# Decoder on one core, two layers as three overlapped parts: reduce layout in part C, loads and E's normalisation one step ahead, turns per kind of step

**Trace summary.** One profiled execution on the slowest core, in us unless ns is written; L12 is line 12 of the kernel. 1 busy time (PEld: TensorE's weight loads), 2 busy tenths in 40 slices (PEclk: granted clock), 3 DMA queues, 4 the chain that ended last, 5 costly groups with the idle time before them and its releaser, 6 DMA issues.

```text
span 6304.2 us, 84912 instructions
## 1 busy us (share of the span) xinstructions
PE 5248.4 (83%) x30880; PEld 3906.8 (62%) x30880; DVE 4718.6 (75%) x9756; ACT 2894.2 (46%) x6658; POOL 1455.0 (23%) x513
## 2 busy tenths in 40 slices
PE   5576987979898797989889798988979898797877
PEld 3454765657576565757656575765657576575545
DVE  3367887878788787877878787787878778786753
ACT  1333554535455453545545354554535455454433
POOL 2032222222122222212222221222222122222210
PEclk6777998989899898989999898998989899898989
DMA  1000000000000000000000000000000000000000
GB/s 38 7 1 13 1 1 15 1 15 1 15 1 1 15 1 15 1 15 1 1 15 1 15 1 15 1 1 15 1 15 1 15 1 1 15 1 8 1 8 2
DMA packets 76771, 45.11 MB, mean 7 GB/s; under 512 B 7306, under 2 KB 75892, under 8 KB 76276
## 3 DMA queue, kind: packets, MB, share of 16 engines
q1 hardware_dynamic: 76276, 38.76, 2.4%
HBM read 36.65 MB, written 2.10 MB: 6 GB/s over the span
## 4 chain that ended last, share of the span: by engine, by line
PE 51%; DVE 26%; issue 11%; ACT 6%; DMA 3%; POOL 2%; SPq 1%; DVEq 0%; POOLq 0%; ACTq 0%
PE ps L1674 9%; PE ps L1664 9%; PE ps L1654 4%; DVE area L1136 4%; PE ps L1396 3%; DVE area L1722 3%; PE ps L1070 3%; PE ps L698 3%; DVE area L1119 3%; PE ps L707 2%; PE ps L317 2%; PE ps L397 2%; DMA area<-in_ctx 2%; DVE area L1145 2%; PE ps L1062 2%
## 5 line engine op out<-in xcount | busy, mean ns | idle before, releaser
L1674 PE MATMUL ps<-kvT,area 128*128 128x512 f32 (+1 forms) x2048 | 1023.1, 582 | 157.9 <-DVE area L1722 151.7
L1664 PE MATMUL ps<-area 128*128 128x128 f32 (+1 forms) x7680 | 1023.0, 278 | 86.0 <-DVE area L1739 81.4
L1722 DVE CUSTOM_DVE_ANT_0 area<-ps,area 128x512 f32<-128x512 f32 (+1 forms) x1024 | 697.0, 681 | 464.5 <-PE ps L1674 459.5
L1664 PEld LDWEIGHTS ps<-area 128*128 128x128 f32 (+1 forms) x7680 | 938.1, 192 | 143.4 <-DVE area L1739 113.7
L1809 ACT ACTIVATE area<-ps 128x512 f32<-128x512 f32 (+1 forms) x1024 | 583.7, 570 | 813.2 <-PE ps L1654 812.8
L1253 POOL TENSOR_TENSOR area<-area 128x2048 f32<-128x2048 f32 x128 | 463.5, 3621 | 1134.9 <-DVE area L1185 817.5
L1654 PEld LDWEIGHTS ps<-ident,area 128*128 128x128 f32 (+1 forms) x3840 | 462.3, 143 | 386.2 <-issue 174.9
L1654 PE MATMUL ps<-ident,area 128*128 128x128 f32 (+1 forms) x3840 | 603.2, 277 | 43.6 <-ACT area L1801 39.4
L1518 POOL TENSOR_TENSOR area<-area 128x1024 f32<-128x1024 f32 x128 | 302.8, 2388 | 1078.6 <-DVE area L1468 583.4
L1265 POOL TENSOR_TENSOR area<-area 128x2048 f32<-128x2048 f32 x96 | 386.7, 4035 | 712.1 <-DVE area L1186 425.8
L1801 ACT ACTIVATE area<-area 128x1857 f32<-128x1857 f32 x256 | 471.7, 1842 | 171.7 <-DVE area L1727 171.2
(11 more groups left out here) (378 smaller groups left out, 9344.0 us busy)
## 6 DMA issues: line engine op xcount, KB each, us to landing
area<-in_ctx SPq DMA_DIRECT2D x32, 768.0 KB
e_mask<-in_mask_BxS_bf SPq DMA_DIRECT2D x16, 200.1 KB, 5.2
X<-in_x SPq DMA_DIRECT2D x16, 128.0 KB, 2.9
out<-X SPq DMA_DIRECT2D x16, 128.0 KB, 1.8
area<-in_ctx SPq DMA_DIRECT2D x32, 32.5 KB
kvT<-in_L_ffn_Wq SPq DMA_DIRECT2D x1, 512.0 KB
area<-in_L_ffn_Wk SPq DMA_DIRECT2D x1, 512.0 KB
f_we<-in_L_ffn_We SPq DMA_DIRECT2D x1, 512.0 KB
```

Of the source, the lines that this page charges most:

```text
L1664: m = pe.matmul(pf[:, 2, 0:P], SE.pT[g % E_RING][0:erows(t), t % 4, :], SE.kv[0:erows(t), t, :], start=t == 0, stop=t == ET - 1)
L1674: pe.matmul(pf[:, 0, 0:hi - lo], SE.q[:, h, P * i:P * i + P], kvT[0][:, lo:hi], start=True, stop=True)\
L1722: mark(v, "vector", v.tensor_tensor_reduce(out=z.s[n % 2][:, lo:hi], in0=pf[:, 0, 0:hi - lo], in1=z.neg[:, lo:hi], scale=1.0, scalar=z.mx[ ...
```

**Old kernel.**

- median of three runs: 6315.3 us (6296.9 to 6319.28)
- the profiled execution: 6305.96 us, span 6304.2 us
- PE busy: 5248.4 us (83%), 30880 matmuls
- DVE busy: 4718.6 us (75%)
- ACT busy: 2894.2 us (46%)
- POOL busy: 1455.0 us (23%)
- chain that ended last: PE 51%, DVE 26%, issue 11%, ACT 6%, DMA 3%, POOL 2%
- L1119, DVE reduce over e, 2048 elements, x128: 473.3 us, 2.7% of the chain
- L1136, DVE reduce over h, 2048 elements, x128: 473.0 us, 3.9% of the chain

**Task.**

```python
for b in range(16):                       # samples are independent
    x = norm(x + L0_attn(x))              # A: 16 heads, windowed attention with latents
    x = norm(x + L0_xattn(x, ctx))        # B: 3 iterations of slot attention and a GRU over 1601 rows
    x = norm(x + L0_ffn(x))               # C: mixture of experts attention, 16 heads, 8 experts, top 2
    x = norm(x + L1_attn(x))              # D: selective state space scan, 256 x 16 states
    x = norm(x + L1_xattn(x, norm(ctx)))  # E: 8 heads over 1601 context rows + 256 latents
    x = norm(x + L1_ffn(x))               # F: top-1 choice of 8 experts
# inside C, per token:
#   v[h, d]  = sum over e of mix[h, e] * pv[e, d]      h: 16, e: 8, d: 64
#   g[e, d]  = sum over h of pick[h, e] * att[h, d]
```

**Change tried.** In C the products and their inputs (the values, the attention output, the picked weights) are laid out so that the summed index is innermost; the last step of the pick is two instructions, one of which writes the weights in the new order. SyncE loads x and the context for part a near the end of the step before, and e's context during the step before, where GpSimd normalises it (`h_pool`) as part of the c work; the copy of the statistics for E is gone. Each kind of step has a list of turns of its own, and the last of the 14 steps with three parts is written out on its own (`last`), so that the loop runs 13 times.

```diff
--- before.py
+++ after.py
 TURNS = {
-    "tensor":
-        "c3 a2 c1 a2 c4 a1 c3 e2 a1 c1 e3 a1 e9 a1 e2 a1 e1 a1 e1 a1 e1 a1 e1 a1 e1 a1 e3 a1 e3 a1 e2 a1 "
...
-    "pool":
-        "e2 a2 c3 a2 c1 a1 c1 a1 c1 a1 c17",
+    "a": {
+        "tensor": "",
...
+    "ac": {
...
+        "pool": "h2 c2 a2 c3 a1 c1 a2 c2 a1 c1 a1 c14",
+    },
+    "ace": {
+        "tensor":
+            "e4 a2 e1 c2 e3 c2 e1 a2 c2 e5 c1 e2 c1 e1 c2 e1 c1 e1 c1 e1 a1 e1 a1 e3 a1 e4 c1 e4 a1 e2 a1 "
...
+        "pool": "c3 a2 c3 a2 c1 a1 c1 a2 c15 h2",
+    },
+    "last": {
...
+    "ce": {
...
+        "pool": "c23 h2",
+    },
...
@@
         res = [sb(f"res{u}", [P, TT, P]) for u in PARTS]
-        AREAS = (9900, 11200, 10680)
+        AREAS = (9900, 11400, 10680)
         area = [sb(f"area{u}", [P, n]) for u, n in enumerate(AREAS)]
...
@@
                 self.k = c(CP, S)
-                self.pv = c(TT, CE, CD)
+                self.pv = c(TT, CD, CE)
                 self.v = c(TT, 8, CD)
@@
                 self.rs = c(CH, TT)
+                self.w = c(TT, CE, CH)
                 early = Carve(u, c.at)
-                self.att = c(TT, CH, CD)
+                self.att = c(TT, CD, CH)
                 self.gate = early(TT, 2, CH, CE)
...
 
-                self.g = self.pv
+                self.g = self.pv.rearrange("p i d e -> p i (d e)").rearrange("p i (e d) -> p i e d", e=CE)
 
@@
             elif i == 11:
-                o = v.tensor_tensor(k1, k1, k2, ALU.add)
+                for k, to in ((1, z.w.rearrange("p i e h -> p i h e")), (0, z.k1[:, :, 0, :, :])):
+                    o = v.tensor_tensor(to, z.k1[:, :, k, :, :], z.k2[:, :, k, :, :], ALU.add)
+                    if k:
+                        mark(v, "vector", o, "C.pick_w")
             elif i in (0, 6):
@@
                 v.wait_ge(*at(f"C.o_p{4 * (j - 1) - 1}"))
-            mark(v, "vector", v.tensor_reduce(z.v[:, i, 4 * (j % 2):4 * (j % 2) + 4, :], z.e.rearrange("p (h e d) -> p h d e", h=4, e=CE), AX.X, ALU.add),
+            mark(v, "vector", v.tensor_reduce(z.v[:, i, 4 * (j % 2):4 * (j % 2) + 4, :], z.e.rearrange("p (h d e) -> p h d e", h=4, e=CE), AX.X, ALU.add),
                  f"C.v{m}")
@@
             v.wait_ge(*at(f"C.prodo{n}"))
-            mark(v, "vector", v.tensor_reduce(z.g[:, i, 2 * c:2 * c + 2, :], c_prod_o(n).rearrange("p (e h d) -> p e d h", e=2, h=CH), AX.X, ALU.add),
+            mark(v, "vector", v.tensor_reduce(z.g[:, i, 2 * c:2 * c + 2, :], c_prod_o(n).rearrange("p (e d h) -> p e d h", e=2, h=CH), AX.X, ALU.add),
                  f"C.g{n}")
@@
             i, c = n // 4, n % 4
-            step(v, "vector", v.tensor_tensor(c_prod_o(n).rearrange("p (e h d) -> p e h d", e=2, h=CH),
-                                              over(z.k1[:, i, 1, :, 2 * c:2 * c + 2].rearrange("p h e -> p e h").unsqueeze(3), [P, 2, CH, CD]),
-                                              over(z.att[:, i:i + 1, :, :], [P, 2, CH, CD]), ALU.mult), f"C.prodo{n}")
-
-        def c_vector(v, ahead):
+            step(v, "vector", v.tensor_tensor(c_prod_o(n).rearrange("p (e d h) -> p e d h", e=2, h=CH),
+                                              over(z.w[:, i, 2 * c:2 * c + 2, :].unsqueeze(2), [P, 2, CD, CH]),
+                                              over(z.att[:, i:i + 1, :, :], [P, 2, CD, CH]), ALU.mult), f"C.prodo{n}")
+
+        def c_vector(v):
             z = SC_
...
             mark(v, "vector", v.tensor_copy(X[1][:, :, :], handed[0][:, :, :]), "C.in")
-            if ahead:
-                v.wait_ge(*at("E.stats"))
             mark(v, "vector", v.tensor_copy(stats[1][:, :, :], stats[0][:, :, :]), "C.stats")
@@
                     step(v, "vector", v.reciprocal(z.rs[:, h, :], z.rs[:, h, :]), f"C.rs{h}")
-                    mark(v, "vector", v.tensor_tensor(z.att[:, :, h, :], pc[:, 2, 0:TT * CD].rearrange("p (i d) -> p i d", i=TT),
+                    mark(v, "vector", v.tensor_tensor(z.att[:, :, :, h], pc[:, 2, 0:TT * CD].rearrange("p (i d) -> p i d", i=TT),
                                                       over(z.rs[:, h, :].unsqueeze(2), [P, TT, CD]), ALU.mult), f"C.att{h}")
@@
             a.wait_ge(*at("C.pv_p"))
-            mark(a, "scalar", a.activation(z.pv.rearrange("p i e d -> p (i e d)"), pc[:, 1:3, :].rearrange("p a b -> p (a b)"), ACT.Copy), "C.pv")
+            mark(a, "scalar", a.activation(z.pv.rearrange("p i d e -> p i e d"), pc[:, 1:3, :].rearrange("p i (e d) -> p i e d", e=CE), ACT.Copy), "C.pv")
             for m in range(C_QK):
@@
                     g.wait_ge(*at(f"C.v{n - 1}"))
-                mark(g, "pool", g.tensor_tensor(z.e.rearrange("p (h e d) -> p h e d", h=4, e=CE),
-                                                over(z.mix[:, i, 4 * j:4 * j + 4, :].unsqueeze(3), [P, 4, CE, CD]),
-                                                over(z.pv[:, i:i + 1, :, :], [P, 4, CE, CD]), ALU.mult), f"C.prodv{n}")
+                mark(g, "pool", g.tensor_tensor(z.e.rearrange("p (h d e) -> p h d e", h=4, e=CE),
+                                                over(z.mix[:, i, 4 * j:4 * j + 4, :].unsqueeze(2), [P, 4, CD, CE]),
+                                                over(z.pv[:, i:i + 1, :, :], [P, 4, CD, CE]), ALU.mult), f"C.prodv{n}")
             groups = [n for n in range(8) if n not in C_PROD_VECTOR]
@@
                     g.wait_ge(*at(f"C.g{groups[k - 2]}"))
-                mark(g, "pool", g.tensor_tensor(c_prod_o(n).rearrange("p (e h d) -> p e h d", e=2, h=CH),
-                                                over(z.k1[:, i, 1, :, 2 * c:2 * c + 2].rearrange("p h e -> p e h").unsqueeze(3), [P, 2, CH, CD]),
-                                                over(z.att[:, i:i + 1, :, :], [P, 2, CH, CD]), ALU.mult), f"C.prodo{n}")
+                mark(g, "pool", g.tensor_tensor(c_prod_o(n).rearrange("p (e d h) -> p e d h", e=2, h=CH),
+                                                over(z.w[:, i, 2 * c:2 * c + 2, :].unsqueeze(2), [P, 2, CD, CH]),
+                                                over(z.att[:, i:i + 1, :, :], [P, 2, CD, CH]), ALU.mult), f"C.prodo{n}")
 
@@
             if kind == "xnT":
-                pe.wait_ge(*at("E.xn"))
                 for j, m in enumerate(tiles):
@@
             mark(v, "vector", v.tensor_copy(X[2][:, :, :], handed[1][:, :, :]), "E.in")
-            mark(v, "vector", v.tensor_copy(stats[2][:, :, :], stats[1][:, :, :]), "E.stats")
-            v.wait_ge(*at("E.stats"))
+            v.wait_ge(*at("E.in"))
             moments(v, "E.l", 2, X[2], 1e-5)
@@
 
-        def e_pool(g):
+        def h_pool(g):
+
             z = SE
...
             g.wait_ge(s_ectx, 32)
-            g.wait_ge(*at("E.stats"))
-            mark(g, "pool", g.tensor_tensor(z.xn, z.xn, over(stats[2][:, 0, :].unsqueeze(2), [P, MT, P]), ALU.subtract), "E.xn0")
-            g.wait_ge(*at("E.xn0"))
-            mark(g, "pool", g.tensor_tensor(z.xn, z.xn, over(stats[2][:, 1, :].unsqueeze(2), [P, MT, P]), ALU.mult), "E.xn")
+            g.wait_ge(*at("C.stats"))
+            mark(g, "pool", g.tensor_tensor(z.xn, z.xn, over(stats[1][:, 0, :].unsqueeze(2), [P, MT, P]), ALU.subtract), "H.xn0")
+            g.wait_ge(*at("H.xn0"))
+            mark(g, "pool", g.tensor_tensor(z.xn, z.xn, over(stats[1][:, 1, :].unsqueeze(2), [P, MT, P]), ALU.mult), "H.xn")
 
...
@@
 
-        STEPS = ("a", "ac", "ace", "ce", "e")
-        FULL = B - 2
+
+        STEPS = ("a", "ac", "ace", "last", "ce", "e")
+        PARTS_OF = {"last": "ace"}
+        FULL = B - 3
 
         def of(names, **parts):
-            return {name: part for name, part in parts.items() if name in names}
+            return {name: part for name, part in parts.items() if name in PARTS_OF.get(names, names)}
 
...
             marks.begin()
-            weave(TURNS["tensor"], **of(names, e=ef_tensor(pe), c=cd_tensor(pe), a=ab_tensor(pe)))
+            weave(TURNS[names]["tensor"], **of(names, e=ef_tensor(pe), c=cd_tensor(pe), a=ab_tensor(pe, names == "a")))
 
...
             marks.begin()
-            weave(TURNS["vector"], **of(names, e=ef_vector(v), c=cd_vector(v, "e" in names), a=ab_vector(v, "c" in names)))
+            weave(TURNS[names]["vector"], **of(names, e=ef_vector(v), c=cd_vector(v, names not in ("a", "ac")),
+                                               a=ab_vector(v, names != "a", names == "a")))
 
...
             marks.begin()
-            weave(TURNS["scalar"], **of(names, e=ef_scalar(a), c=cd_scalar(a), a=ab_scalar(a)))
+            weave(TURNS[names]["scalar"], **of(names, e=ef_scalar(a), c=cd_scalar(a), a=ab_scalar(a)))
 
...
             marks.begin()
-            weave(TURNS["pool"], **of(names, e=e_pool(g), c=cd_pool(g), a=a_pool(g)))
-
-        def step_sync(sp, first, third, last=False):
-            if first is not None:
-                sp.dma_start(X[0][:, :, :], x_in[first]).then_inc(s_x, 16)
-                load_context(sp, SB.p[:, :, 0:P], w["ctx_1024"][first], s_ctx)
-            if third is not None:
```

(106 more changed lines are left out.)

**Effect.** The kernel now needs 4.6% less time.

The kernel after takes 6021.1 us (median of four runs, 6010.28 to 6041.7) against 6317.3 us: a ratio of 0.954, 95% interval 0.951 to 0.958, or 296 us less. The prediction said 5965 us with a range of 5820 to 6130. The profiled execution of the kernel before took 6306.0 us, 11 less than the median, so the two profiles lie 281 us apart.

A forecast was written before the change was run, and what follows sets the result against it. TensorE was taken as the nearest bound, busy 318 of 368.8 us per step. Gains of 22 us in each of 14 steps gave 6315 - 308 + 14 - 50 = 5970 us; predicted 5965 us, from 5820 to 6130.

The forecast's parts named there:

- The reduces: C's 16 strided reduces per step, each 1.27 us shorter: 20 us of VectorE, 9 us of it on the path.
- The slower products of GpSimd: Way to lose: reordered products, strided writes and misfitting turns outweigh the reduces; 8 us per step makes 6430 us; chance slower 0.04.
- The loads and the normalisation ahead: At the step's start, context load and two GpSimd passes leave; 5 of TensorE's 7.3 idle us there are gained.
- The turns: Turns fitted to each kind of step let e's work fill tails and holes: another 8 us per step.
- The steps that are not in the loop: In the other four steps, reduces (10 us in each of two) and loads (some 10 in each of three) give about 50 us.
- The wait for x and the context at a step's end: Added wait for the loads of x at a step's end costs perhaps 1 us each, 14 us in all.

**Why the prediction was right, and where its terms were off.**

The total was right: 5965 us was forecast, 6021.1 us was measured, and the forecast gain of 350 us came in as 296. **The main cause of the gain is the layout in C, which takes each of its 16 reduces per step from 3.70 to 2.28 us of VectorE, given its full worth by the turns and the loads ahead.** With the old layout put back alone the kernel took 6313.4 us, 0 gain within the interval (ratio 1.000, 0.999 to 1.001). With the layout alone it took 6186.5 us, 131 us less. The other 165 us need the new turns, and 121 of them the loads ahead too: the layout with the new turns but the loads at the start of the step took 6142.5 us, and the layout with the loads ahead under the old turns 6212.0 us, more than the layout alone. So the three are not terms of a sum.

The forecast was such a sum: 22 us in each of 14 steps (9 for the reduces, 5 for the loads and 8 for the turns), 50 us outside them, and 14 us lost to a wait. That it came so near is in part luck. By the profiled executions the loop's steps gave 13.6 us each, 118 us less in all than forecast, the other steps gave some 41 us more, and the wait of 14 us didn't come.

**The reduces, forecast at 9 us in each step that has all three parts.** The size per instruction was underestimated: 1.27 us less was read from another reduce, 1.42 us was measured. The share on the path was nearly right for the old order, 8.1 us per step (368.1 to 360.0 us), and far off for the order that was built: with loads ahead and new turns the same change of layout brings 19.1 us per step (373.6 to 354.5 us) of 22.7. Not all of the 19.1 need be the reduces' share of the path, since the new turns were fitted to the new layout and cost 5.5 us per step under the old one. Either way, how much of an instruction comes out of the step depends on the order of the streams; a share from the chain of before holds for that order.

**The slower products of GpSimd, which I had only among the ways to lose.** They went from 3.62 to 4.51 us over experts and from 3.69 to 4.54 us over heads (medians), with inputs and output in the new order. With the layout alone VectorE waits 45.8 us for them ahead of the reduces over heads, where it waited 0.1 us. With the products at their old speed in the kernel after (the same work, though its sums are then of the wrong elements), it took 5975.6 us: the slower products cost 46 us, 3.7 us in each step with all parts. The miss of the total was 56 us; without this cost it would have been about 10, with the larger misses above still cancelling.

**The loads and the normalisation ahead, forecast at 5 us per step.** Alone they bring nothing: 6318.3 against 6317.1 us. E did start 5.5 us sooner after the store, and was still 5.1 us ahead at its last matmuls. Then GpSimd's two passes over the context, moved to the end of the step, held up VectorE in the layer norm that F waits for: a tensor_scalar of 0.17 us took 2.40 us, and a tensor_tensor of another part, which stands between the layer norm's instructions, took 2.94 us in place of 0.29. Together that is 4.9 us more, and it happens in each of the 14 steps with three parts. I had moved the passes off the start of the step without asking what they meet at the end. The same collision stands in the kernel after: there the tensor_scalar of that layer norm takes 2.27 us, and the tensor_tensor that follows it in VectorE's stream 2.47 in place of 0.43,

```profile
3016.81 2.96 POOL L1899 TENSOR_TENSOR area<-area,stats 128x1664 f32<-128x1664 f32 x1 [18.93 <-DMA area<-in_ctx]
...
3017.52 2.27 DVE L270 TENSOR_SCALAR lnt<-lnt 128x2 f32<-128x2 f32 x1
3019.83 0.69 DVE L933 TENSOR_REDUCE area<-ps 128x2 f32<-128x512 f32 x1
3019.85 2.96 POOL L1901 TENSOR_TENSOR area<-area,stats 128x1664 f32<-128x1664 f32 x1
...
3020.63 2.47 DVE L925 TENSOR_TENSOR area<-area 128x258 f32<-128x258 f32 x1
```

(the timeline of the kernel after: VectorE's instructions beside GpSimd's passes; the reduce, whose input is in PSUM, keeps its 0.69 us). The Trainium skill, page "SBUF — State Buffer", section "Who interferes with whom", says that GpSimd and VectorE lock a port pair against each other for a whole instruction where VectorE's has two SBUF inputs or runs in a two-port mode, and that a tensor_reduce doesn't contend. The trace agrees with all three kinds of instruction. C's reduces, which read SBUF, keep their 2.28 us beside GpSimd's products too.

**What the loads ahead are for.** The new turns send TensorE to E's context first. With the loads back at the start of the step it stands 24.7 us at a boundary in place of 10.4 and the kernel takes 6142.5 us, 121 us more than after. In the last step, which has only E and F, the loads ahead bring 12.7 us by themselves (227.2 to 214.5 us). With the old layout and the old turns that is lost again elsewhere: the step ce takes 342.8 us in place of 326.2, and the stretch to the first store 970.5 in place of 963.2. No run shows why.

**The turns, forecast at 8 us per step.** That was right with layout and loads in place, 362.2 to 354.5 us, and right only there: with the layout alone they bring nothing in these steps (360.0 to 361.1 us; the 44 us of the whole kernel come from the steps where a part is missing), and with the loads ahead and the old layout they cost 5.5 us per step (368.1 to 373.6 us). The forecast 22 us per step became 13.6.

**The steps that are not in the loop, forecast at 50 us.** They gave some 91 us by the profiled executions: 35 us in a and ac (48.8 to the first store less 13.6 for the step ace in it), 42.5 in ce and 13.0 in e. The term was undersized because it counted only the reduces and the loads there, and no turns. It also took its 96 idle us of TensorE from a window of 289 us, which is only part of the step ac (323 us, 108 idle). With layout and loads ahead but the old list, a and ac took 46 us more than after (968.2 against 914.3 us, less 7.7) and ce 35 us more (318.7 against 283.7). One list that is made for three parts leaves holes when a part is missing. The windows of the steps ac and ce in the kernel before show TensorE idle for 108 of 323 and 72 of 323 us (start:end, length, busy us of TensorE, its weight load, VectorE, ScalarE and GpSimd, granted clock, DMA share, GB/s):

```profile
282.60:606.10 323.50, 215.00 (x959) 150.94 (x959) 222.45 (x362) 108.33 (x294) 82.77 (x28) 0.74 0.01 3
5753.60:6076.90 323.30, 251.77 (x1382) 176.52 (x1382) 215.56 (x395) 127.84 (x263) 78.06 (x24) 0.91 0.02 4
```

After the change these are 84 of 285 and 46 of 284 us. The granted clock in ac rose from 0.74 to 0.78 (1 being the level of 2.4 GHz), with less idle time, and the same matmuls took 201 us in place of 215.

**The wait for x and the context at a step's end, forecast at a cost of 1 us.** It isn't seen: the next step's first DMA comes 2.8 us after the store of the result in after, and 4.1 us in before.

What stays open: why the new turns with the old layout (and the loads ahead) are 5.5 us per step slower than the old turns. With them GpSimd waits 707 us in all for VectorE's longer reduces, where it waits 454 us in the kernel before and 428 us in the kernel after, but no run puts the loss at one place. The new turns alone, with neither of the other two parts, weren't run, and which turn does what wasn't tried. The last step written out and the dropped copy of the statistics weren't taken apart from the loads ahead; the kernel with those and the loads ahead alone gained nothing.

**What to carry to other kernels.**

Price a shorter instruction by what releases the next one at its place: here the same 22.7 us of VectorE per step were worth 8.1 us in one order of the streams and 19.1 in another. Look at the producer too: once the reduce was the shorter of the pair, its slower product cost 3.7 us per step. Where engines run fixed interleaved streams, a load that is issued earlier can be worth nothing until the consumer's turns are moved to where the data now is (here nothing alone, and 121 us with the new turns), and such turns lose time if the data isn't there. When GpSimd work is moved, look at which VectorE instructions with two SBUF inputs, or tensor_scalars, it will stand beside: here instructions of 0.2 to 0.4 us waited for passes of 3 us.

**What the runs showed of the hardware.**

- GpSimd's float32 product of 2048 elements took 3.62 us (over heads 3.69) where one input is repeated along the innermost 64 elements, and 4.51 us where it is repeated one level further out, the same for inner rows of 8 and of 16 elements (medians 4511 and 4536 ns). Per element that is 1.77 and 2.20 ns. Two other instructions of GpSimd in these kernels fit: the pass over E's context, with a statistic repeated along the innermost 128, took 2.96 us for 1664 elements (1.78 ns each), and D's product of 1024 elements, with rows of 256 and one input repeated further out, 2.36 us (2.30 ns each). So the place of the repetition goes with the time, and the length of the row doesn't. The Trainium skill, page "GPSIMD Engine Reference", section "Elementwise — side-by-side cycle accounting", gives 4497 ns for an addition of two float32 inputs of 2048 elements; the products of after agree, those of before are faster.
- VectorE's reduce of 2048 float32 elements took 3.70 us with its input strided by 256 bytes, and 2.28 us with neighbouring elements (1.81 and 1.11 ns each). The Trainium skill, page "Advanced Engine Details and Errata", section "SBUF Cachelines", names a penalty where each access falls on another line of 16 bytes; the trace agrees in direction.
- VectorE's scan of 1024 elements has a median of 2.28 us in all kernels, but single ones took up to 4.4 us. In the kernel before, the 32 scans of 128 that took more than 2.4 us all ran beside a tensor instruction of GpSimd, and none of the other 96 did; with the new turns one of 128 did. The sum over the 128 was 333.6 us in the kernel before and 294.2 to 294.3 us in each of the four kernels with the new turns, 39 us less of VectorE's busy time that no changed instruction shows. GpSimd's passes over E's context took more than that back in the kernel after: beside them 15 small tensor_scalars and 14 tensor_tensors of VectorE took 62 us longer than their like elsewhere.
